# Padding the 48-row matmuls of the gram stage to 128 rows with zeros

## The chip, the cores and the metric

The program runs on one core of one Trainium2 chip, as one launch. The metric is device microseconds (us) of the whole program; lower is better. Times of the stages are read from one profiled execution.

## What is computed

The reference is a chain of four layers on an image `x` of 4 x 48 x 256 x 256 float32, each adding to its input what it computes from a group-normalised copy. Only the first layer matters here:

```python
qkv = conv1x1(gn(x), qkv_w)              # 48 -> 144 channels
qkv = depthwise3x3(qkv, dw_w, pad=1)
q, k, v = split(qkv)                     # each [b, 1, 48, h*w]
attn = softmax(l2norm(q) @ l2norm(k).T * temperature)   # 48 x 48 for each b
x = x + conv1x1(attn @ v, proj_w)
```

The attention matrix of each image needs only the products of the 96 q and k channels over all pixels, a 96 x 96 gram matrix. Layers two and three are sweeps over rows and columns, layer four a gated network with an 8 x 8 Fourier filter. In the gated stage the products at L1800 and L1801 load `hid_a` or `hid_c` (128 rows) and stream `w_out[:, 0]` or `w_out[:, 1]`; rows 0 to 63 of `hid_c` are cleared at L1867 and never written again, and those of `w_out[:, 1]` are zero in the input (L2208 to L2210).

## The kernel before, in words

`build` runs stages (`Phase`) one after another; at the end of each stage all engines meet, so nothing of one stage runs beside the next. The first stages are: `correlation_phase` (the correlations of the image with itself at small shifts, 48 x 48 each, left in the tiles `first` and `second`), `norm_phase` (the group norm's scale and shift of every image), `gram_phase` (the stage that is changed), `taps_phase`, `attention_phase` and `value_phase`.

`gram_phase` (L1330) makes the gram matrices of the four images, B = 4, with C = 48 channels and HID = 96 q and k channels. All its tiles are float32. Its engines do this:

- SyncE loads the border pixels into `edge`, the weights into `w2`, `dw2`, `dw1`, and moves the upper half of the correlations to partitions 0 to 47 (`low`, `odd`).
- GpSimd clears `ring` (L1380), one memset. ScalarE then writes the normalised border into it (L1387), four activations, and later copies the ring's products out of PSUM, once as they are and once negated (L1396, L1397).
- VectorE makes the taps (L1405, L1407), then for every image the corrected correlations `corr` (L1413 to L1420), and then for every image in turn the scaled taps (L1425, L1426), the copy of the first product `u` (L1428), the copy of its transpose (L1430, L1431) and the copy of the finished gram matrix (L1433).
- TensorE works through four rounds, one for each image b, in this fixed order: the border products `ring_of(b)` (L1448, 30 matmuls: `ring` of 48 rows and 86 or 128 columns is loaded, `taps` of 48 rows and 96 columns streams); the products of `corr` and `scaled` (L1460, 18 matmuls of 48 rows); five transposes (L1466); ten products of the transposed with the scaled taps and ten of the negated with the plain border (L1476, L1477, L1479), all into one PSUM tile.

In the trace each of these float32 matmuls stands as two instructions, so 60 for a ring and 36 for L1460. The waits between the engines are semaphores: TensorE waits for `made` (the taps), `normed` (the border of the image), `corrected` and `weighted` ahead of L1460, `copied` ahead of the transposes, and `turned_out` and `ring_out` ahead of the last group.

Of the kernel before, what the change touches and what calls it, by code (L numbers as in the profile page):

```python
# [20 lines left out]
ACT = mybir.ActivationFunctionType  # L21
ALU = mybir.AluOpType
AX_X = mybir.AxisListType.X

B, C, H, W = 4, 48, 256, 256
C2 = 2 * C
# [10 lines left out]
HID = 96  # L37
# [1074 lines left out]
REACH = 3  # L1112
# [3 lines left out]
SPAN = 5 * C  # L1116
SIDE = 2 * C
# [206 lines left out]
TAPS2 = 5  # L1324
# [5 lines left out]
def gram_phase(nc, p, first, second, scale, shift, gram):  # L1330
# [7 lines left out]


    with Phase(nc, "qk") as ph:  # L1340
        taps, pairs = ph.sb("taps", [C, 9, HID]), ph.sb("pairs", [C2, TAPS2, HID])
        w2, dw2 = ph.sb("w2", [C2, HID]), ph.sb("dw2", [C2, TAPS2, HID])
        dw1 = ph.sb("dw1", [C, 9, HID])
        scaled = [ph.sb(f"scaled{k}", [C, 9, HID]) for k in range(2)]
        scaled2 = [ph.sb(f"scaled2{k}", [C2, TAPS2, HID]) for k in range(2)]
        low = ph.sb("low", [C, B, REACH, SPAN])
        odd = ph.sb("odd", [C, B, REACH - 1, SPAN])
        corr = ph.sb("corr", [C, B, REACH, SPAN])
        edge = ph.sb("edge", [C, B, 4, W])
        ring = ph.sb("ring", [C, B, 4, W + 4])  # L1350
        u = [ph.sb(f"u{k}", [HID, 9 * C]) for k in range(2)]
        turned = [ph.sb(f"turned{k}", [C2, TAPS2, HID]) for k in range(2)]
        out = [ph.sb(f"out{k}", [128, len(BORDER), HID]) for k in range(2)]
# [7 lines left out]
        cleared, made, summed = ph.sem("cleared"), ph.sem("made"), ph.sem("summed")  # L1361
        corrected, weighted, normed = ph.sem("corrected"), ph.sem("weighted"), ph.sem("normed")
# [4 lines left out]
        @block.sync  # L1367
        def _(sp):
            sp.dma_start(edge[:, :, :, :], p["x_ring"]).then_inc(edge_in, 16)
            for j in range(2):  # L1370
                half = slice(C * j, C * j + C)
                sp.dma_start(w2[half], p["qk_w"][half]).then_inc(loaded, 16)
                sp.dma_start(dw2[half], p["qk_dw"][j:j + 1].to_broadcast([C, TAPS2, HID])).then_inc(loaded, 16)
                sp.dma_start(dw1[:, j:9:2], p["qk_dw"][j:j + 1, 0:TAPS2 - j].to_broadcast([C, TAPS2 - j, HID])).then_inc(loaded, 16)
            sp.dma_start(low[:, :, :, :], first[C:C2]).then_inc(moved, 16)
            sp.dma_start(odd[:, :, :, :], second[C:C2, :, :, C:C + SPAN]).then_inc(moved, 16)

        @block.gpsimd
        def _(pool):
            nc.gpsimd.memset(ring[:, :, :, :], 0.0).then_inc(cleared, 1)  # L1380

        @block.scalar
        def _(act):
            act.wait_ge(cleared, 1)
            act.wait_ge(edge_in, 16)
            for b in range(B):
                nc.scalar.activation(ring[:, b, :, 2:2 + W], edge[:, b], ACT.Identity, bias=shift[0:C, b:b + 1],  # L1387
                                     scale=scale[0:C, b:b + 1]).then_inc(normed, 1)
            for b in range(B):
                act.wait_ge(ringed, 2 * b + 2)  # L1390
                if b >= 2:
                    act.wait_ge(folded, b - 1)
                for i, j, n in ((0, 5, EDGES[0][1]), (5, 6, EDGES[0][1]), (6, 10, FLANKS[0][1])):
                    k = i % HALF_BORDER
                    s = pr[i // HALF_BORDER][0:n, k * HID:(k + j - i) * HID].rearrange("p (t n) -> p t n", n=HID)
                    nc.scalar.copy(out[b % 2][0:n, i:j], s)  # L1396
                    last = nc.scalar.mul(minus[b % 2][0:n, i:j], s, -1.0)  # L1397
                last.then_inc(ring_out, 1)

        @block.vector  # L1400
        def _(dve):
            v = nc.vector
            dve.wait_ge(loaded, 96)
            for t in range(9):
                v.tensor_tensor(taps[:, t], w2[0:C], dw1[:, t], ALU.mult)  # L1405
            for t in range(TAPS2):
                ins = v.tensor_tensor(pairs[:, t], w2[:, :], dw2[:, t], ALU.mult)  # L1407
            ins.then_inc(made, 1)
            dve.wait_ge(moved, 32)
            down, side, rest = slice(1, REACH), slice(0, SIDE), slice(SIDE + C, SPAN)  # L1410
            for b in range(B):
                hi = first[0:C, b]
                v.tensor_copy(corr[:, b, 0, side], low[:, b, 0, side])  # L1413
                v.scalar_tensor_tensor(out=corr[:, b, 0, SIDE:SIDE + C], in0=hi[:, 0, SIDE:SIDE + C], scalar=0.5,
                                       in1=low[:, b, 0, SIDE:SIDE + C], op0=ALU.mult, op1=ALU.add)
                v.tensor_tensor(corr[:, b, 0, rest], hi[:, 0, rest], low[:, b, 0, rest], ALU.add)
                v.tensor_tensor(corr[:, b, down], hi[:, down], low[:, b, down], ALU.add)
                v.tensor_tensor(odd[:, b], odd[:, b], second[0:C, b, :, 0:SPAN], ALU.add).then_inc(summed, 1)
                dve.wait_ge(summed, b + 1)
                v.tensor_tensor(corr[:, b, down], corr[:, b, down], odd[:, b], ALU.add).then_inc(corrected, 1)  # L1420
            dve.wait_ge(made, 1)
            for b in range(B):
                if b >= 2:
                    dve.wait_ge(folded, b - 1)
                v.tensor_scalar(scaled[b % 2][:, :, :], taps[:, :, :], scale[0:C, b:b + 1], None, ALU.mult)  # L1425
                v.tensor_scalar(scaled2[b % 2][:, :, :], pairs[:, :, :], scale[:, b:b + 1], None, ALU.mult).then_inc(weighted, 1)  # L1426
                dve.wait_ge(mixed, b + 1)
                v.tensor_copy(u[b % 2][:, :], pu[b % 2][0:HID, 0:9 * C]).then_inc(copied, 1)  # L1428
                dve.wait_ge(turning, b + 1)
                v.tensor_copy(turned[b % 2][:, 0:4], pt[0:C2, 0:4 * HID].rearrange("p (t n) -> p t n", n=HID))  # L1430
                v.tensor_copy(turned[b % 2][0:C, 4], pt[0:C, 4 * HID:5 * HID]).then_inc(turned_out, 1)  # L1431
                dve.wait_ge(folded, b + 1)
                v.tensor_copy(gram[:, b, :], pg[b % 2][0:HID, 0:HID]).then_inc(taken, 1)  # L1433
# [638 lines left out]
def build(nc, p, out):  # L2072
# [5 lines left out]
    with Phase(nc, "all") as ph:  # L2078
# [6 lines left out]
        with Phase(nc, "l0") as l0:  # L2085
            gram = l0.sb("gram", [HID, B, HID])
            with Phase(nc, "cr") as cr:
                first, second = cr.sb("first", [C2, B, REACH, SPAN]), cr.sb("second", [C2, B, REACH - 1, SPAN + C])
                correlation_phase(nc, p, stats, group_avg, first, second)
                norm_phase(nc, stats, group_avg, scale, shift)  # L2090
                gram_phase(nc, p, first, second, scale, shift, gram)
            w_v = [l0.sb(f"w_v_{q}", [k, B, len(TILES6) // 2, C], F32R) for q, k in WEIGHTS]
            with Phase(nc, "vt") as vt:
                p["v_taps"] = vt.sb("v_taps", [C, len(TILES6), C2])
                taps_phase(nc, p)
                attention_phase(nc, p, gram, w_v)
            value_phase(nc, p["x"], scale, shift, w_v, dram["x1"], stats)
# [130 lines left out]
```

## Time and profile before

| | us |
|---|---|
| median of 3 runs | 9964.94 (9964.52 to 9971.9) |
| the profiled execution's own time | 9950.86 |
| its span, first to last instruction | 9948.9 |
| what lies around the span | 2.0 |
| mean granted TensorE clock over the span | 0.964 |

The profile names a tile by its stage and its name: `qk_` is `gram_phase`, `co_` the correlations, `va_` the value stage, `du_` and `rl_` the sweeps, `kn_` the kernels, `gf_` the gated stage, `fi_` the filter. PE is TensorE's matmuls, PEld its weight loads, DVE VectorE, ACT ScalarE, POOL GpSimd. A form such as `48*128 48x96` is a matmul whose loaded operand has 48 rows and 128 columns and whose streamed operand has 48 rows and 96 columns. [...]

### The profile page before, as it was taken

How to read it: one execution, taken by the hardware profiler on the slowest of the kernel's cores; microseconds unless marked ns; L12 is line 12 of the kernel's file. 1: busy time of each engine (PE TensorE's matmuls, PEld its weight loads, DVE VectorE, ACT ScalarE, POOL GpSimd, SP SyncE). 2: the span in 40 equal slices, each digit the busy share in tenths (PEclk: the TensorE clock that was granted, in tenths of full speed). 3: DMA queues.
4: the chain of work that ended last, by engine and by line, in shares of the span. 5: the costliest groups of instructions: out<-in, count | busy, mean ns of one | idle time of the engine just before them, and what ended most of it. 6: DMA issues, size and time to landing. Idle time of an engine off the chain costs nothing. (4 is left out here: it accounts for less than half of the span.)

```text
span 9948.9 us, 201608 instructions
## 1 busy us (share of the span) xinstructions
PE 9313.7 (94%) x67960; PEld 8650.2 (87%) x67960; DVE 7576.8 (76%) x17507; ACT 3784.7 (38%) x3827; POOL 4816.3 (48%) x4443
## 2 busy tenths in 40 slices
PE   6999789998999899997999989988599999999989
PEld 5999756668999899997999989988599999999954
DVE  7778256666888688997888868878589888889844
ACT  2323155542235400442225510277555555555510
POOL 3555043434555455775555545656355454555500
PEclk9999699998999999998999999999799999999999
DMA  6553078777845555686865555499667677767679
GB/s 203 173 167 120 9 176 201 196 183 147 177 133 177 165 177 177 207 272 149 177 146 171 178 168 179 164 285 294 143 100 102 102 103 103 104 98 107 99 270 360
DMA packets 1175324, 1657.09 MB, mean 167 GB/s; under 512 B 828986, under 2 KB 1076096, under 8 KB 1105536
## 3 DMA queue, kind: packets, MB, share of 16 engines
q1 hardware_dynamic: 1174752, 1649.95, 64.9%
q8 instruction: 299, 4.90, 0.2%
q14 instruction: 273, 2.24, 0.1%
HBM read 845.92 MB, written 578.81 MB: 143 GB/s over the span
## 5 line engine op out<-in xcount | busy, mean ns | idle before, releaser
L273 PE MATMUL du_sum<-du_high,sw_down_high 96*96 96x256 f32 x6132 | 1080.9, 285 | 70.1 <-DVE du_high L320 42.8
L273 PE MATMUL du_sum<-du_low,sw_down_high 96*96 96x256 f32 x6132 | 1115.8, 290 | 0.2
L273 PE MATMUL du_sum<-du_high,sw_down_low 96*96 96x256 f32 x6132 | 1073.4, 283 | 1.5 <-issue 1.5
L730 POOL TENSOR_TENSOR rl_wide<-rl_wide,rl_state 96x512 f32<-96x512 f32 x510 | 843.7, 1654 | 384.6 <-ACT rl_state L644 384.6
L1817 PE MATMUL gf_four<-gf_full_high,l_w_hid_full_high 128*128 128x256 f32 x3072 | 883.5, 288 | 48.2 <-DMA gf_left<-gf_full_high 44.9
L273 PEld LDWEIGHTS du_sum<-du_high,sw_down_high 96*96 96x96 f32 x6132 | 825.5, 164 | 78.0 <-DVE du_high L320 44.7
L331 POOL TENSOR_TENSOR du_low<-du_lines,du_high 96x128 fp32r<-96x128 f32 (+1 forms) x1024 | 617.2, 603 | 565.8 <-DVE du_lines L321 565.8
L974 POOL TENSOR_TENSOR gf_full_low<-gf_sums,gf_full_high 96x2080 fp32r<-96x2080 f32 x128 | 596.1, 4657 | 592.5 <-DVE gf_hid_a L1905 587.6
L1817 PE MATMUL gf_four<-gf_full_low,l_w_hid_full_high 128*128 128x256 f32 x3072 | 869.0, 283 | 9.6 <-ACT gf_full_low L927 9.6
L331 POOL TENSOR_TENSOR rl_low<-rl_lines,rl_high 96x128 fp32r<-96x128 f32 (+1 forms) x1024 | 616.7, 602 | 532.9 <-DVE rl_lines L321 532.9
L1817 PE MATMUL gf_four<-gf_full_high,l_w_hid_full_low 128*128 128x256 f32 x3072 | 872.4, 284 | 0.0
L1817 PE MATMUL gf_four<-gf_left,l_w_hid_left_twice 128*128 128x256 f32 x3072 | 870.5, 283 | 0.0
L1817 PE MATMUL gf_four<-gf_left,l_w_hid_left_low 128*128 128x256 f32 x3072 | 869.1, 283 | 0.0
L331 POOL TENSOR_TENSOR du_low<-du_state,du_high 96x128 fp32r<-96x128 f32 x1020 | 615.2, 603 | 518.7 <-DVE du_state L321 518.7
L968 POOL TENSOR_TENSOR gf_sums<-gf_block 96x520 f32<-96x520 f32 x512 | 602.7, 1207 | 544.2 <-DVE gf_hid_a L1905 535.9
L273 PEld LDWEIGHTS du_sum<-du_high,sw_down_low 96*96 96x96 f32 x6132 | 827.9, 164 | 1.6 <-issue 1.6
L273 PEld LDWEIGHTS du_sum<-du_low,sw_down_high 96*96 96x96 f32 x6132 | 792.8, 163 | 36.9 <-issue 1.1
L436 ACT COPY du_wide<-du_state 96x512 f32<-96x512 f32 x510 | 622.6, 1221 | 510.1 <-DVE du_state L321 510.1
L637 ACT COPY rl_sum<-rl_lines 96x512 f32<-96x512 f32 x510 | 325.7, 639 | 1195.5 <-DVE rl_lines L321 1195.5
L1283 POOL TENSOR_TENSOR co_low<-co_raw,co_high 128x2880 fp32r<-128x2880 f32 x64 | 509.1, 7955 | 516.4 <-ACT co_high L1275 516.4
L1301 PE MATMUL co_x_rest<-co_high,co_pair 128*96 128x432 f32 x2048 | 709.8, 360 | 0.0
L974 POOL TENSOR_TENSOR va_full_low<-va_block,va_full_high 96x1300 fp32r<-96x1300 f32 x128 | 384.7, 3025 | 556.3 <-ACT va_full_high L916 556.3
(232 smaller groups left out, 25952.1 us busy)
## 6 DMA issues: line engine op xcount, KB each, us to landing
co_raw<-in_x_chunks SPq DMA_DIRECT2D x64, 1728.0 KB, 7.0
du_wide<-x SPq DMA_DIRECT2D x64, 1536.0 KB, 20.7
up<-du_wide SPq DMA_DIRECT2D x128, 768.0 KB, 12.3
down<-du_lines SPq DMA_DIRECT2D x28, 3072.0 KB, 27.5
right<-rl_lines SPq DMA_DIRECT2D x28, 3072.0 KB, 19.3
rl_wide<-up SPq DMA_DIRECT2D x32, 2048.0 KB, 8.6
rl_wide<-x SPq DMA_DIRECT2D x32, 2048.0 KB, 16.5
x<-rl_wide SPq DMA_DIRECT2D x32, 2048.0 KB, 11.0
```

Source lines behind the costliest of these rows:

```text
L273: mm = self.nc.tensor.matmul(self.half_line(r, c), w[0:kk, k, :], x[0:kk, (r - 1) % RING, 2 * c:2 * c + 2, k:k + PAIRS], start=(n == 0 and ...
L331: self.nc.gpsimd.tensor_tensor(self.low_of(r, 2 * c, nb), state[:, 0:nb], self.high_of(r, 2 * c, nb), ALU.subtract)\
L436: nc.scalar.copy(result(k, r), by_sub_block(state[:, (TURN + r) % DEPTH])).then_inc(placed, 1)
L637: nc.scalar.copy(ch.line(t), lines[n % 2][:, at].rearrange("p b n -> p (b n)")).then_inc(ch.filled, 1)
L730: nc.gpsimd.tensor_tensor(at, at, by_sub_block(row), ALU.add).then_inc(placed, 1)
L968: last = g.tensor_tensor(self.sums4[:, 4 * t:4 * t + 4, :], d[x], d[y], op)
L974: g.tensor_tensor(self.full["low"][u % self.slots][0:C2, :, :], rows, self.full["high"][u % self.slots][0:C2, :, :], ALU.subtract).then_in ...
L1283: nc.gpsimd.tensor_tensor(low[n % SPLITS][:, :, :], raw[n % RAW_TILES][:, 1:NR, :], high[n % SPLITS][:, 1:NR, :], ALU.subtract)\
L1301: nc.tensor.matmul(s[0:C2, 0:REACH * (hi - lo)], w, high[:, y:y + REACH, lo:hi], start=begin and at == a, stop=end and at == a + 1)
L1817: mm = nc.tensor.matmul(four[tile][t // 2][:, (t % 2) * HN:(t % 2 + 1) * HN], w[0:k, t, 128 * tile:128 * tile + 128], px[0:k, 4 * t + 2 * ...
```

## The change

The four tiles that feed the 48-row matmuls (`taps`, `scaled`, `corr`, `ring`) get 128 partitions. GpSimd clears all of them, and the other engines write partitions 0 to 47 only, so the added 80 rows stay zero in both operands. The matmul lines themselves are not edited, as they take whole tiles; each now has 128 rows. Semaphore `cleared` counts the memsets, and ScalarE and VectorE wait for theirs before they write.

```diff
-        taps, pairs = ph.sb("taps", [C, 9, HID]), ph.sb("pairs", [C2, TAPS2, HID])
+        taps, pairs = ph.sb("taps", [128, 9, HID]), ph.sb("pairs", [C2, TAPS2, HID])
...
-        scaled = [ph.sb(f"scaled{k}", [C, 9, HID]) for k in range(2)]
+        scaled = [ph.sb(f"scaled{k}", [128, 9, HID]) for k in range(2)]
...
-        corr = ph.sb("corr", [C, B, REACH, SPAN])
+        corr = ph.sb("corr", [128, B, REACH, SPAN])
...
-        ring = ph.sb("ring", [C, B, 4, W + 4])
+        ring = ph.sb("ring", [128, B, 4, W + 4])
...
         def _(pool):
+            nc.gpsimd.memset(taps[:, :, :], 0.0).then_inc(cleared, 1)
             nc.gpsimd.memset(ring[:, :, :, :], 0.0).then_inc(cleared, 1)
+            for b in range(B):
+                nc.gpsimd.memset(corr[:, b], 0.0).then_inc(cleared, 1)
+            for k in range(2):
+                nc.gpsimd.memset(scaled[k][:, :, :], 0.0).then_inc(cleared, 1)
...
-            act.wait_ge(cleared, 1)
+            act.wait_ge(cleared, 2)
...
-                nc.scalar.activation(ring[:, b, :, 2:2 + W], edge[:, b], ACT.Identity, bias=shift[0:C, b:b + 1],
+                nc.scalar.activation(ring[0:C, b, :, 2:2 + W], edge[:, b], ACT.Identity, bias=shift[0:C, b:b + 1],
...
             dve.wait_ge(loaded, 96)
+            dve.wait_ge(cleared, 1)
             for t in range(9):
-                v.tensor_tensor(taps[:, t], w2[0:C], dw1[:, t], ALU.mult)
+                v.tensor_tensor(taps[0:C, t], w2[0:C], dw1[:, t], ALU.mult)
...
             for b in range(B):
+                dve.wait_ge(cleared, 3 + b)
                 hi = first[0:C, b]
...
-                v.tensor_tensor(corr[:, b, down], corr[:, b, down], odd[:, b], ALU.add).then_inc(corrected, 1)
+                v.tensor_tensor(corr[0:C, b, down], corr[0:C, b, down], odd[:, b], ALU.add).then_inc(corrected, 1)
...
-                v.tensor_scalar(scaled[b % 2][:, :, :], taps[:, :, :], scale[0:C, b:b + 1], None, ALU.mult)
+                if b < 2:
+                    dve.wait_ge(cleared, 2 + B + b + 1)
+                v.tensor_scalar(scaled[b % 2][0:C, :, :], taps[0:C, :, :], scale[0:C, b:b + 1], None, ALU.mult)
```

## Rows read from the trace of the kernel before

**Rows 1.** The page: the busy time of each engine.
```profile
PE 9313.7 (94%) x67960; PEld 8650.2 (87%) x67960; DVE 7576.8 (76%) x17507; ACT 3784.7 (38%) x3827; POOL 4816.3 (48%) x4443
```

**Rows 2.** Stretches, TensorE alone: us, PE busy (x), PEclk, DMA share, GB/s.
```profile
1070.50:1194.80 124.30, 116.46 (x584) 0.50 0.01 2
...
1276.70:1281.70 5.00, 4.95 (x12) 0.50 0.63 131
...
2282.48:2288.70 6.22, 6.22 (x29) 0.50 1.14 177
...
7110.00:7115.10 5.10, 5.10 (x32) 0.50 0.02 3
...
9507.70:9511.30 3.60, 3.56 (x18) 0.56 0.00 0
9511.30:9513.20 1.90, 1.87 (x16) 0.94 0.00 0
```

**Rows 3.** Groups by form, TensorE, gram stage: the 48-row matmuls.
```profile
L1460 PE MATMUL qk_pu<-qk_corr,qk_scaled 48*96 48x144 f32 x144 | 35.5, 445 | 1.8 <-DVE qk_scaled L1426 1.8
L1448 PE MATMUL qk_pr<-qk_taps,qk_ring 48*86 48x96 f32 x144 | 24.2, 364 | 14.8 <-DVE qk_pairs L1407 14.8
L1448 PE MATMUL qk_pr<-qk_taps,qk_ring 48*128 48x96 f32 x96 | 21.3, 417 | 0.0
```

**Rows 4.** Timeline, gram stage: start us, us, what [idle before]; first and third round.
```profile
1070.53 11.18 PE L1448 MATMUL qk_pr<-qk_taps,qk_ring 48*86 48x96 f32 x60 [14.76 <-DVE qk_pairs L1407]
...
1082.87 0.45 DVE L1426 TENSOR_SCALAR qk_scaled<-qk_pairs,all_scale 96x480 f32<-96x480 f32 x1
...
1083.47 8.92 PE L1460 MATMUL qk_pu<-qk_corr,qk_scaled 48*96 48x144 f32 x36 [1.76 <-DVE qk_scaled L1426]
...
1133.64 11.17 PE L1448 MATMUL qk_pr<-qk_taps,qk_ring 48*86 48x96 f32 x60
...
1154.14 2.08 PE L1466 MATMUL qk_pt<-all_ident,qk_u 96*96 96x96 f32 x10 [0.69 <-DVE qk_u L1428]
...
1157.03 0.63 PE L1476 MATMUL qk_pg<-qk_scaled,qk_turned 96*96 96x96 f32 x2 [0.81 <-DVE qk_turned L1431]
...
1164.16 11.17 PE L1448 MATMUL qk_pr<-qk_taps,qk_ring 48*86 48x96 f32 x60
```

**Rows 5.** Timeline: matmuls of the second ring, and of the gated stage's end.
```profile
1109.60 4.68 PE L1448 MATMUL qk_pr<-qk_taps,qk_ring 48*128 48x96 f32 x21
...
9509.22 0.63 PE L1800 MATMUL gf_px_sum<-gf_w_out,gf_hid_a 128*128 128x96 f32 x2
9509.65 0.64 PE L1801 MATMUL gf_px_sum<-gf_w_out,gf_hid_c 128*128 128x96 f32 x2
...
9512.34 0.39 PE L1801 MATMUL gf_px_sum<-gf_w_out,gf_hid_c 128*128 128x96 f32 x2
9512.56 0.39 PE L1800 MATMUL gf_px_sum<-gf_w_out,gf_hid_a 128*128 128x96 f32 x2
```

**Rows 6.** The tile gf_hid_c: who clears half of it (xcount: ns, starts, forms).
```profile
L1867 DVE MEMSET gf_hid_c<- x2: 912/912/912, 7137.0 to 7138.1; 64x1024 f32 x2
```

**Rows 7.** Waits in the gram stage: TensorE's queue between two groups of rounds.
```profile
PEld qk_pr L1448 <- issue: 0.5, 3, 0.2
```

**Rows 8.** Stretches, all engines: us, PE, PEld, DVE, ACT, POOL busy (x), PEclk, DMA share, GB/s.
```profile
6459.50:6463.20 3.70, 1.90 (x17) 1.67 (x16) 2.02 (x5) 3.34 (x5) 1.18 (x1) 1.00 1.16 416
6463.20:6466.60 3.40, 3.40 (x19) 3.40 (x18) 2.38 (x6) 3.40 (x6) 2.58 (x3) 0.53 0.83 214
...
9553.80:9597.00 43.20, 40.45 (x102) 19.14 (x103) 18.58 (x45) 2.54 (x5) 0.00 (x0) 1.00 0.96 368
```

**Rows 9.** Timeline, start of the gram stage: the clearing and what uses it.
```profile
1057.17 3.56 POOL L1380 MEMSET qk_ring<- 48x4160 f32 x1 [31.18 <-POOLq L56]
...
1065.67 4.63 ACT L1387 ACTIVATE qk_ring<-qk_edge,all_shift,all_scale 48x1024 f32<-48x1024 f32 x4 [9.60 <-DMA qk_edge<-in_x_ring]
1068.04 1.60 DVE L1405 TENSOR_TENSOR qk_taps<-qk_w,qk_dw 48x96 f32<-48x96 f32 x9 [11.57 <-DMA qk_dw<-in_qk_dw]
```

More of the change, by code:

```diff
@@ L1411, in _ @@
             for b in range(B):
+                dve.wait_ge(cleared, 3 + b)
                 hi = first[0:C, b]
-                v.tensor_copy(corr[:, b, 0, side], low[:, b, 0, side])
-                v.scalar_tensor_tensor(out=corr[:, b, 0, SIDE:SIDE + C], in0=hi[:, 0, SIDE:SIDE + C], scalar=0.5,
+                v.tensor_copy(corr[0:C, b, 0, side], low[:, b, 0, side])
+                v.scalar_tensor_tensor(out=corr[0:C, b, 0, SIDE:SIDE + C], in0=hi[:, 0, SIDE:SIDE + C], scalar=0.5,
                                        in1=low[:, b, 0, SIDE:SIDE + C], op0=ALU.mult, op1=ALU.add)
-                v.tensor_tensor(corr[:, b, 0, rest], hi[:, 0, rest], low[:, b, 0, rest], ALU.add)
-                v.tensor_tensor(corr[:, b, down], hi[:, down], low[:, b, down], ALU.add)
+                v.tensor_tensor(corr[0:C, b, 0, rest], hi[:, 0, rest], low[:, b, 0, rest], ALU.add)
+                v.tensor_tensor(corr[0:C, b, down], hi[:, down], low[:, b, down], ALU.add)
                 v.tensor_tensor(odd[:, b], odd[:, b], second[0:C, b, :, 0:SPAN], ALU.add).then_inc(summed, 1)
                 dve.wait_ge(summed, b + 1)
-                v.tensor_tensor(corr[:, b, down], corr[:, b, down], odd[:, b], ALU.add).then_inc(corrected, 1)
+                v.tensor_tensor(corr[0:C, b, down], corr[0:C, b, down], odd[:, b], ALU.add).then_inc(corrected, 1)
             dve.wait_ge(made, 1)
```

## The prediction, made before the changed kernel was run

> **What bounds the kernel now.** I read the page's busy times first: TensorE is busy for 94% of the span [rows 1], so any stage in which it works is likely to be its own. Then stretches of the trace around the edit. [...] The timeline shows what a round is made of. The third goes from 1133.64 to 1164.16, 30.52 us, of which TensorE stands idle for 0.69 and 0.81 us at the two hand-overs to VectorE (before the transposes and before the last group) [rows 4]; 29.0 us are matmuls.
>
> **Why the clock is low, and whether rows matter.** A stream of the value stage (128 rows) rose to the high level after 5.0 us at 0.50, one of the sweep (96 rows) after 6.2, one of the kernels stage (96 rows, float32 with 96 columns as in the gram stage) after 5.1, and the last of the gated stage (128 rows, float32) after 3.6 [rows 2]. The gram stage is as dense as they are: its border products and L1460 are two unbroken streams of 11.2 and 8.9 us in the first round [rows 4], and the clock never moved. What sets them apart is 48 rows. The rest of a round, with 86 to 128 rows, is broken by the hand-overs. So I read: a dense stream of 48 rows doesn't lift the clock, one of 96 or 128 rows does, in some 5 us.
>
> **Do zero rows count?** In half of the gated stage's last matmuls, those with `hid_c`, 64 of the 128 rows are zero in both operands: VectorE clears them once [rows 6] and `w_out` has zeros there. They alternate with full ones, and the clock still rose. Counting only rows with data they would average 96 rows in a stream that is also slowed by its 128-column loads. It is the nearest row there is, and it has the very shape of the padded border products, `128*128 128x96`. I take it that zero rows count.
>
> **Does a matmul with 128 rows take longer?** At 0.50 the gated stage's take 0.43 us for two [rows 5]. The ring's with 48 rows and the same columns: 21 in 4.68 us, less one drain of 0.42 [rows 3, 5], 0.213 each. The same. At the high clock two take 0.22 us [rows 5], 0.52 of the low time. I use 0.52 for all of the stage: one microsecond of matmuls at low becomes 0.52, a gain of 0.48.
>
> **The sum.**
>
> - Rounds two to four. 29.0 x 0.48 = 13.9 us each if all is at high. The last matmul's drain at each hand-over shrinks less, so I take 13.5; 12.5 if a tenth of the work didn't scale. Three rounds: 40.5.
> - Round one. The border products start low and rise after some 5 us, ending near 1079 in place of 1081.7. It gains nothing: L1460 waits for VectorE's scaled taps, which end at 1082.87 + 0.45 = 1083.32 [rows 4], by a chain that no clock shortens. TensorE, idle for 1.76 us there now, will be idle for 4 to 5, and I expect the clock to fall again: in the sweep 1.8 us without work in 3.7 were enough [rows 8]. What follows is 8.92 us of L1460, 2.08 of transposes and about 7.1 for the last group (1157.03 to 1164.16 in round three), 18.1 x 0.48 = 8.7. L1460 starts low; the four rises above took 3.6 to 6.2 us [rows 2], 5.0 on average, and each low microsecond forfeits 0.48: 2.4. Round one: 6.3.
> - Between two rounds TensorE goes from 128-row to 48-row matmuls, and its queue shows 0.17 us, three times [rows 7]. I expect that to go with the change of height: 0.5.
> - Hand-overs. The transposes lie between two stops, so for 3 us TensorE is fed about a third of the time. In the sweep the clock fell behind a stretch with work for 1.90 of 3.70 us; in 43.2 us of the filter, with 2.8 us of idle time spread out, it stayed high [rows 8]. So a hand-over can cost the clock in some rounds, by how it falls. Then the last group and the next ring's start run low, some 6.6 us, forfeiting 3.2. I take 0.7 such falls over the stage: 2.2. None gives 0; one in every round 12 (the last has no ring behind it).
> - Clearing. POOL's `ring` takes 3.56 us for 4160 elements a row [rows 9], 0.86 ns each. The new memsets are 864 + 4 x 720 + 2 x 864 elements a row: 4.7 us. POOL would end at 1065.6. The `taps` memset goes first, so `ring` is clear at 1061.5, and ScalarE starts only at 1065.67 (the border's landing); VectorE's taps wait for weights until 1068.04 [rows 9], `corr` and the scaled taps come later still. Even if 128 partitions cost 128/48 of the price, `ring` would be clear at 1068.7 and its first image written by 1069.9, before TensorE starts at 1070.53; so this costs nothing. If the cover went, 4.7 us would show.
> - VectorE's seven new waits find their semaphore raised. Behind them is the chain to 1083.32; I put 0.3 us on it, between 0 and 1.
>
> Sum: 6.3 + 40.5 + 0.5 - 2.2 - 0.3 = 44.8, so 45 us. The profiled execution took 9950.86 us, 2.0 of it outside the span: it would take 9906. The median of the runs is 9964.94, 14 us above it, and the same difference gives 9920, my forecast. The stages behind start at the low clock now and would then too.
>
> **Rivals.**
>
> - **Nothing changes: it isn't rows.** [...] For it: nothing here shows a stream with 80 of 128 rows zero in every matmul. Against: the half-zero stream rose. Time: 9965, chance 0.09.
> - **The clock falls at every hand-over.** The streams of 128 rows lift it, the transposes drop it, four times. Without any fall the sum is 44.8 + 2.2 = 47; 47 - 12 = 35: 9930. For it: a third of the time fed, over 3 us. Against: the streams on both sides are dense, and single stops of up to 0.8 us are short. Chance 0.13; inside my range.
> - **Slower: the high matmul costs more.** The padded matmuls are 144 + 96 + 144 = 384 instructions [rows 3]. If a load or stream of 128 rows took longer than one of 48 and the clock stayed low, each 0.052 us more would be 20 us, and from there on the kernel is measurably slower; at the 0.01 us that equal readings can hide it is 4 us, 9969. For it: nothing. Against: 0.213 on both sides. Chance of over 20 us: 0.01.
>
> **How the numbers follow.** The clock rises and mostly holds, my forecast: 0.77; with the rival of every fall 0.90. About 0.2%, 20 us, is what a measurement of this kernel can tell from no change. All rising cases but a few give 33 us or more, so faster 0.90, same 0.09, slower 0.01. Bounds of the mechanism: 33 us (every fall, 12.5 a round would take off 3 more but not both at once) to 51 (no fall, the clock surviving the first stop: + 2.4, 13.9 a round: + 1.2, and no falls: + 2.2). That is 9914 to 9932; the medians move by up to 8 us between runs, and the profiled one lay 14 below, so 9903 to 9940. What is left out is mainly the rival of no change.
>
> **What would show it.** PEclk 1.00 in most of the stage, first within 7 us of the first ring's start; the ring's pair of instructions at 0.22 us; rounds of 17 us where 30.5 stood; the stop before L1460 in round one at 4 to 5 us and a low stretch behind it; the stage's TensorE work in 77 to 82 us; all later stages unchanged. PEclk at 0.50 throughout would prove me wrong, and so would a high clock with rounds above 22 us.

## The result

The changed kernel takes 10012.97 us in the median of 5 runs (9998.83 to 10015.12), the kernel before 9964.52 in five: the ratio is 1.0046, 95% interval [1.0031, 1.0061]. It is slower by 48 us where 45 us less were forecast, so the forecast missed in sign. The profiled execution took 9998.83 us with a span of 9996.6.

The gram stage did what was forecast. Stretches of the changed kernel, TensorE alone (us, PE busy (x), PEclk, DMA share, GB/s), against the first of [rows 2]; PEclk is the share of TensorE's full clock that was granted, so 0.50 is half of it:

```profile
1069.80:1145.80 76.00, 66.02 (x584) 0.94 0.02 3
```

The stage's TensorE work takes 75.9 us in place of 124.2, at a mean granted clock of 0.94. Its timeline, first and third round, to be read beside [rows 4] (the lines have moved: L1448, L1460, L1466 and L1476 of the kernel before are L1457, L1469, L1475 and L1485 here):

```profile
1069.84 8.80 PE L1457 MATMUL qk_pr<-qk_taps,qk_ring 128*86 128x96 f32 x60 [15.05 <-DVE qk_pairs L1413]
1082.51 6.29 PE L1469 MATMUL qk_pu<-qk_corr,qk_scaled 128*96 128x144 f32 x36 [3.87 <-DVE qk_scaled L1435]
...
1112.08 5.81 PE L1457 MATMUL qk_pr<-qk_taps,qk_ring 128*86 128x96 f32 x60
1117.73 4.58 PE L1469 MATMUL qk_pu<-qk_corr,qk_scaled 128*96 128x144 f32 x36
1123.00 1.21 PE L1475 MATMUL qk_pt<-all_ident,qk_u 96*96 96x96 f32 x10 [0.70 <-DVE qk_u L1437]
1125.02 0.41 PE L1485 MATMUL qk_pg<-qk_scaled,qk_turned 96*96 96x96 f32 x2 [0.81 <-DVE qk_turned L1440]
...
1128.83 5.81 PE L1457 MATMUL qk_pr<-qk_taps,qk_ring 128*86 128x96 f32 x60
```

The third round is 16.75 us long, was 30.52. The two hand-overs are idle for 0.70 and 0.81 us as before. The clearing lies where it was put. `ring` is clear at 1060.5 us, 4.4 us before ScalarE writes the first border at 1064.94, and all of it is done at 1064.6, before VectorE writes its first tap at 1067.34:

```profile
1056.19 0.82 POOL L1380 MEMSET qk_taps<- 128x864 f32 x1 [31.20 <-POOLq L56]
1056.95 3.57 POOL L1381 MEMSET qk_ring<- 128x4160 f32 x1
1060.45 2.62 POOL L1383 MEMSET qk_corr<- 128x720 f32 x4
1063.01 1.58 POOL L1385 MEMSET qk_scaled<- 128x864 f32 x2
```

So where did it go? Stretches by stage, VectorE alone (us, DVE busy (x), PEclk, DMA share, GB/s): the gram stage with the taps, the stage of the down sweep of layer one (down over the rows and back up), and that of layer two:

```profile
1055.93:1154.73 98.80, 25.48 (x87) 0.85 0.15 22
...
2205.51:3387.87 1182.36, 914.19 (x2555) 0.98 0.64 160
...
4562.31:5843.10 1280.79, 913.74 (x2555) 0.94 0.59 148
```

The same three in the kernel before:

```profile
1056.91:1203.91 147.00, 25.49 (x87) 0.50 0.10 15
...
2251.37:3438.66 1187.29, 914.22 (x2555) 0.98 0.64 159
...
4613.08:5795.23 1182.15, 914.11 (x2555) 0.98 0.64 160
```

The gram stage gives 48.2 us; the down sweep of layer two, 3400 us later and not touched by the diff, costs 98.6. The other stages are within 5 us of before. In that sweep VectorE does the same work (913.7 us busy, 914.1 before), so it stands idle longer. Its waits in the stretch 4700 to 5250 us (us in total, times, longest):

```profile
DVE du_high L320 <- issue: 88.7, 12, 11.1
PEld du_sum L273 <- DVE du_high L320: 80.6, 12, 10.7
DVE du_high L320 <- PE du_sum L273: 79.4, 202, 1.2
```

The first row has no counterpart before: twelve times VectorE waits for nothing that the profile shows, 88.7 us in all, and TensorE waits for VectorE. The timeline of VectorE shows one pair of them:

```profile
4821.09 0.41 DVE L321 TENSOR_TENSOR du_lines<-du_sum,du_wide 96x256 f32<-96x256 f32 x1
4825.36 0.42 DVE L320 TENSOR_TENSOR du_high<-du_sum,du_wide 96x256 fp32r<-96x256 f32 x1 [3.86 <-issue]
4825.70 0.41 DVE L321 TENSOR_TENSOR du_lines<-du_sum,du_wide 96x256 f32<-96x256 f32 x1
4826.15 0.29 DVE L324 TENSOR_TENSOR du_low<-du_lines,du_high 96x128 fp32r<-96x128 f32 x1
4837.32 0.42 DVE L320 TENSOR_TENSOR du_high<-du_sum,du_wide 96x256 fp32r<-96x256 f32 x1 [10.89 <-issue]
```

The pairs come six times, some 87 us apart, which is one turn of the sweep's loop (32 rows). Each costs the stops, 14.8 us in this pair, and some low-clock time behind them (PEclk is 0.50 from 4837.3 to 4844 us). The trace also tells where in the loop they stand. A turn holds 64 instructions of L320; 128 of them have started ahead of the first pair, 192 ahead of the second. So the first stop of a pair lies exactly where VectorE jumps back to the start of the loop, and the loop (`dve.Fori(1, NB // 2)`, seven turns) jumps back six times. The transfers of the stretch 4700 to 5250 us tell more. Of queue 14, which the profile marks as instruction:

```profile
q14 instruction: 31, 0.25, 0.2%
```

In the same stretch of the sweep before (4751 to 5301 us) there are 5 such packets:

```profile
q14 instruction: 5, 0.04, 0.0%
```

Three of the five packets of a turn fall into the 17 us of its pair of stops. On the page of the whole program the queue has 304, before 273:

```profile
span 9996.6 us, 201618 instructions
PE 9286.0 (93%) x67960; PEld 8618.5 (86%) x67960; DVE 7562.7 (76%) x17507; ACT 3785.3 (38%) x3827; POOL 4821.4 (48%) x4450
...
q14 instruction: 304, 2.48, 0.1%
```

The program has 10 instructions more than before: 7 are POOL's memsets, and 3 go with VectorE's new waits, as the kernel below without these waits has 7 more in all. The two turns from 4821 to 4995 us have five packets each, and the stage of the sweep has 43, before 13. The theory, my inference from packets and stops that come together: three more instructions ahead of the loop moved it to a place in VectorE's program at which every jump back waits for instructions. The rival: the stops come from the shift in time (everything after the gram stage starts 49 us sooner) or from what the new stage leaves behind.

### The profile page after: what moved, and what is told of

It is laid out like the page before. It is cut to its first block and busy times, and to the rows that moved or that the text cites. A ratio compares the mean times of both kernels' runs of the same rounds, so it can differ in the third digit from the quotient of the medians.

```text
span 9996.6 us, 201618 instructions
## 1 busy us (share of the span) xinstructions
PE 9286.0 (93%) x67960; PEld 8618.5 (86%) x67960; DVE 7562.7 (76%) x17507; ACT 3785.3 (38%) x3827; POOL 4821.4 (48%) x4450
## 5 line engine op out<-in xcount | busy, mean ns | idle before, releaser
L273 PE MATMUL du_sum<-du_high,sw_down_high 96*96 96x256 f32 x6132 | 1088.2, 286 | 146.6 <-DVE du_high L320 119.6
L320 DVE TENSOR_TENSOR du_high<-du_sum,du_wide 96x256 fp32r<-96x256 f32 x1024 | 430.9, 421 | 358.1 <-PE du_sum L273 186.5
## 6 DMA issues: line engine op xcount, KB each, us to landing
right<-rl_lines SPq DMA_DIRECT2D x28, 3072.0 KB, 19.4
```

The lines of the kernel that those rows point to most:

```text
L273: mm = self.nc.tensor.matmul(self.half_line(r, c), w[0:kk, k, :], x[0:kk, (r - 1) % RING, 2 * c:2 * c + 2, k:k + PAIRS], start=(n == 0 and ...
L320: self.nc.vector.tensor_tensor(view(self.high_of(r, 2 * c, 2)), total, row_in, ALU.add).then_inc(self.rounded[c], 1)
```

## The experiments

**The placement alone, without the change.** The kernel before, with n small memsets of VectorE at the end of the gram stage:

```diff
+        spare = ph.sb("spare", [C2, 3])
...
                 v.tensor_copy(gram[:, b, :], pg[b % 2][0:HID, 0:HID]).then_inc(taken, 1)
+            for j in range(3):
+                v.memset(spare[:, j:j + 1], 0.0)
```

For n = 3:

> The kernel before with three one-column memsets of VectorE added at the end of the gram stage (0.2 to 0.3 us of work, onto a spare tile), so that VectorE's program is three instructions longer ahead of the sweeps, as it is in the changed kernel. Theory, code placement: the down sweep of layer two shows six stops of some 10.9 and six of some 3.9 us ahead of VectorE's L320 with nothing released, as in the changed kernel, and the program takes 9965 + 97 = 10062 us with the gram stage as before at 124 us. Rival, the shift in time: the stops come because the sweeps start 49 us sooner, or from what the new stage leaves behind; then nothing changes here and it takes 9965.

Measured: 10070.89 us against 9969.28 for the kernel before, run beside it, ratio 1.0100 [1.0083, 1.0117]. The gram stage is as before (146.6 us), the down sweep of layer two takes 1282.2 us. VectorE's wait, longest row of the sweep:

```profile
DVE du_high L320 <- issue: 89.6, 12, 11.2
```

So three instructions that clear three columns bring the whole loss, at the same six turns, with nothing of the change in place and the gram stage as long as ever. The rival falls here, and twice more below, in kernels whose gram stage is as short as the changed one's and whose sweeps show no stops.

**The change with VectorE's program as long as before.** SyncE waits for the clearing in VectorE's place (and GpSimd clears `ring` last, which ScalarE waits for):

```diff
         def _(sp):
             sp.dma_start(edge[:, :, :, :], p["x_ring"]).then_inc(edge_in, 16)
+            sp.wait_ge(cleared, 1)
...
+            sp.wait_ge(cleared, 1 + B + 2)
             sp.dma_start(low[:, :, :, :], first[C:C2]).then_inc(moved, 16)
...
             dve.wait_ge(loaded, 96)
-            dve.wait_ge(cleared, 1)
...
-                dve.wait_ge(cleared, 3 + b)
...
-                if b < 2:
-                    dve.wait_ge(cleared, 2 + B + b + 1)
```

> The changed kernel with VectorE's new waits taken away and SyncE waiting for the clearing instead, ahead of the weight loads and of the move of low and odd (ring is cleared last), so that VectorE's program is as long as before the change. Theory, code placement: no stops in the sweep, the gram stage about 47 us shorter (corr starts some 1.6 us later), 9918 us. Rival: as it has the same gram stage and the same shift, the stops stay, 10014.

Measured: 9921.23 us, ratio 0.9955 [0.9938, 0.9971]. No stops in the sweeps, the gram stage with the taps 100.8 us and both down sweeps as before:

```profile
1065.34:1166.13 100.79, 25.49 (x87) 0.84 0.15 22
...
2216.87:3400.28 1183.41, 914.07 (x2555) 0.98 0.64 160
...
4575.10:5758.30 1183.20, 913.96 (x2555) 0.98 0.64 160
```

This is the gain that the forecast was about, 48 us, once the placement is undone.

**Other lengths.** Twelve memsets more in the changed kernel, which makes VectorE's program fifteen longer than before:

> The changed kernel with twelve one-column memsets of VectorE added at the end of the gram stage. Theory, code placement: twelve instructions more move the loop of the down sweep past the bad place, the stops go, and what the faster gram stage gives is left: 9965 - 49 + 1 = 9917 us. Rival, the shift in time or what the new stage leaves behind: the twelve memsets change nothing but 1 us, and it takes 10014.

Measured: 10027.56 us, 1.0062 [1.0046, 1.0079]. I had it wrong: the stops left layer two and came in layer one, where the same loop is built a second time. Its down sweep takes 1282.2 us, that of layer two 1185.0. VectorE's waits in it:

```profile
DVE du_low L324 <- issue: 67.2, 6, 11.5
...
DVE du_high L320 <- issue: 22.2, 6, 3.9
```

The theory stands, but this loop is in the program twice, and each has its own bad place: that of layer two at three more instructions, that of layer one at fifteen. The kernel before with twelve:

> The kernel before with twelve one-column memsets of VectorE at the end of the gram stage. Theory, code placement: past the bad place, no stops, 9966 us. Rival, that any longer program of VectorE brings the stops: 10060.

Measured: 9980.37 us, 1.0008 [0.9998, 1.0017], no stops in either sweep. Twelve is a good length for the sweeps, so the changed kernel with nine memsets, which with the three for its waits makes twelve, should be too:

> The changed kernel with nine one-column memsets of VectorE at the end of the gram stage: VectorE's program is then twelve instructions longer than before the change, as in the kernel before with twelve, which showed no stops. Theory, code placement: no stops in either down sweep, the gram stage at 99 us from its start to the next stage's, 9969 - 48 = 9921 us. Rival, that the stops belong to the changed stage whenever VectorE carries more instructions: stops of some 15 us for each turn of a loop, 10015 or above.

Measured: 9918.99 us, 0.9960 [0.9946, 0.9974], no stops, sweeps of 1184.0 and 1184.7 us. This run tells the most, as it adds instructions to a slow kernel and makes it faster: from 1.0046 to 0.9960 of the kernel before, some 86 us. The length is not good everywhere, though. In the value stage VectorE runs a loop of three turns (`dve.Fori(0, B - 1)`), which jumps back twice, and now it stands idle there twice behind "issue":

```profile
DVE va_w_full_high L1709 <- issue: 4.6, 2, 2.5
```

Between 1250 and 2180 us queue 14 has 46 packets in this kernel and 45 in those with 8, 12 and 15 instructions more, against 35 or 36 in the changed kernel, in the kernel before with up to 3 more, and with SyncE's waits. The idle time there is 3 to 6 us in all. Three more kernels, executed once each, bound the bad place of layer two:

> The kernel before with one memset more. The kernel before has no stops, with three memsets more it has them in layer two. Theory: the loop's last instructions cross a fixed place of the program by one to three instructions; with one more I give an even chance that the stops are there already, all six of full length (10.9 us) or none. Rival, that the loss grows with the number of instructions: a third of the 97 us.

> The kernel before with two memsets more. Theory: stops of full length or none, and if one more memset had them, this one has them too: 10062 or 9965. Rival, a loss that grows with the number: 65 us.

> The kernel before with eight memsets more, between three (stops in layer two) and twelve (none). [...] If there are stops, they are all in layer two and of full length, 10062; if not, 9966.

With one 9959.25 us, with two 9963.12, without stops; with eight 10060.64, the down sweep of layer two 1284.0 us. So the loss does not grow with the number: nothing up to two, all of it at three. With eight there is one stop in each turn in place of two:

```profile
DVE du_high L320 <- issue: 90.5, 6, 15.4
```

Of the lengths tried, 0, 1, 2 and 12 more are good for both sweeps, 3 and 8 are bad in layer two, 15 in layer one.

**Rows and the clock.** The kernel with SyncE's waits, with 96, then with 64 in place of 128 partitions in the four tiles:

> The changed kernel with SyncE's waits (9921 us) and 96 in place of 128 rows. Theory, rows set whether a dense stream lifts the clock, and zero rows count: 96 rows lifted it in the sweeps, in unbroken streams; the border products at 96 rows with gaps may not, L1460's do. Rounds of 17 to 24 us, the gram stage 5 to 25 us longer than with 128, 9926 to 9946. Rival, only the full height of the array lifts it in this stage: 9969.

> The same with 64 rows. Theory, rows in proportion: too few, as 80 rows of the filter's first products left the clock low; granted clock 0.50 throughout, rounds of 30.5 us, 9969. Rival, that any added rows or the clearing itself bring the gain: 9921.

96 rows: 9922.21 us, 0.9964 [0.9950, 0.9978]. 64 rows: 9970.1 us, 1.0010 [1.0000, 1.0020]. TensorE's stretch of the gram stage (us, PE busy (x), PEclk, DMA share, GB/s), with 96 rows:

```profile
1077.00:1159.70 82.70, 71.73 (x583) 0.86 0.03 4
```

The same with 64 rows:

```profile
1081.00:1205.60 124.60, 116.17 (x584) 0.50 0.02 3
```

And with 128 rows (SyncE's waits alone):

```profile
1078.80:1156.90 78.10, 65.81 (x584) 0.92 0.03 4
```

With 64 rows the clock stays at 0.50 and a round takes 30.5 us, though everything is cleared and waited for in the same way; so it is the height that lifts it. With 96 rows it is lifted nearly as well, and the two times can't be told apart. The filter's first products, of 80 rows, ran for 3.75 us at 0.50 in the kernel before (at 9532.19 us), and the clock rose 6.4 us after their start, behind products of 128 rows; one stream of 96 rows took 6.2 us as well [rows 2], so this doesn't tell whether 80 rows lift it. Padding the border products alone:

```diff
-                        last = mm(pu[b % 2][0:HID, 3 * C * to:3 * C * (to + 1)], scaled[b % 2][:, 3 * sy + sx, :],
-                                  corr[:, b, to - sy, C * (2 - sx):C * (5 - sx)], start=(i == 0), stop=(i == 3 * to + 2))
+                        last = mm(pu[b % 2][0:HID, 3 * C * to:3 * C * (to + 1)], scaled[b % 2][0:C, 3 * sy + sx, :],
+                                  corr[0:C, b, to - sy, C * (2 - sx):C * (5 - sx)], start=(i == 0), stop=(i == 3 * to + 2))
```

> The same with 128 rows for the border products alone; L1460 multiplies over 48 rows again (corr and scaled are still cleared). Theory: the border products lift the clock each round, L1460 lets it fall within a few us and the last group doesn't lift it again; a gain of 10 to 22 us of the 48, so 9947 to 9959. Rival, once high it stays high under any dense stream: 9925.

Measured: 9934.25 us, 0.9969 [0.9960, 0.9979], 24 us gained where I expected 10 to 22. The stage's TensorE work takes 98.1 us, the clock is at 0.69. Its second round:

```profile
1111.29 7.41 PE L1455 MATMUL qk_pr<-qk_taps,qk_ring 128*86 128x96 f32 x60
1118.62 4.65 PE L1467 MATMUL qk_pu<-qk_corr,qk_scaled 48*96 48x144 f32 x36
1123.97 1.40 PE L1473 MATMUL qk_pt<-all_ident,qk_u 96*96 96x96 f32 x10 [0.70 <-DVE qk_u L1435]
1126.18 0.63 PE L1483 MATMUL qk_pg<-qk_scaled,qk_turned 96*96 96x96 f32 x2 [0.81 <-DVE qk_turned L1438]
```

The 48-row products (L1460 of the kernel before, L1467 here) run all through at the high clock, in 4.65 us where 128 rows take 4.58, so at this clock the height cost these products no time. The clock falls at 1124.8 us, in the transposes, and in rounds three and four again within 1 us of the end of this stream (1145.3 and 1165.8 us). In the changed kernel the same hand-overs come behind a stream of 128 rows, and the clock stays high in all three rounds. So padding the border products alone brings about half of the gain. That a 48-row stream holds the clock is not shown: in the changed kernel the clock stayed high about as long while TensorE did nothing, from 1078.64 to 1082.51 us:

```profile
1078.00:1082.50 4.50, 0.64 (x6) 1.00 0.00 0
```

**The stop in round one.** The kernel with SyncE's waits, and VectorE's scaled taps of the first image right behind its `corr` (`weigh(b)` stands for the two instructions that make the scaled taps of image b):

```diff
                 v.tensor_tensor(corr[0:C, b, down], corr[0:C, b, down], odd[:, b], ALU.add).then_inc(corrected, 1)
+                if b == 0:
+                    dve.wait_ge(made, 1)
+                    weigh(0)
```

> The changed kernel with SyncE's waits and VectorE's work of the gram stage in another order: the scaled taps of the first image right behind its corr, then corr of the other three; no instruction more or less. Theory: the stop of TensorE ahead of L1460 in round one (4 to 7 us in the runs so far) and the low stretch behind it go, the gram stage is 5 to 9 us shorter than its 100.8, 9914 us, and there are no stops in the sweeps. The difference to 9921 is below what the times can tell; the trace shows it. Rival: VectorE comes late with u of round one, as the other three corr are ahead of it, and the stop only moves: the stage stays at 100.8.

Measured: 9910.11 us against 9975.96, ratio 0.9935 [0.9921, 0.9948]. The stop is gone:

```profile
1078.97 8.66 PE L1462 MATMUL qk_pr<-qk_taps,qk_ring 128*86 128x96 f32 x60 [14.94 <-DVE qk_pairs L1414]
...
1087.46 4.58 PE L1474 MATMUL qk_pu<-qk_corr,qk_scaled 128*96 128x144 f32 x36
```

Round one takes 22.6 us (26.2 with SyncE's waits alone), but in this execution the clock fell for 6.8 us at two hand-overs (round two: 19.4 us in place of 16.8), so the stage is only 1.4 us shorter, 99.4. The two intervals overlap, [0.9921, 0.9948] and [0.9938, 0.9971], so whether the 3.6 us of round one are worth anything in the median is not shown by the times. I had expected a stage shorter by 5 to 9 us.

## Why the prediction was wrong

Its sum for the stage came near: 44.8 us forecast, 48.3 measured. What failed is the step on VectorE's seven new waits: "Behind them is the chain to 1083.32; I put 0.3 us on it, between 0 and 1." I priced them as time on the chain behind them; as such they cost nothing that the trace shows. But three instructions more came with them, and these, by their place in the program, cost 98.6 us in a sweep that starts 3400 us later. With it fell "all later stages unchanged". The only rival that was slower had the wrong mechanism: a matmul of 128 rows took no longer than one of 48 (L1460's at the high clock, 286 and 283 ns). No rival had a loss outside of the stage.

- **The clock.** The border products rose in round one, high from 1075.9 us on, 6.1 us after their start; forecast some 5. In the other kernels with 128 or 96 rows there it took 3.1 to 6.0. Zero rows count, as only they differ between 64 rows (0.50 over the stage) and 96 or 128 (0.86 and 0.92). That 48 rows don't lift it has better support than the prediction gave: from round two on the border products and L1460 of the kernel before are one unbroken stream of 20 us, all at 0.50.
- **Rounds two to four.** Forecast 13.5 us each, measured 30.5 - 16.8 = 13.7.
- **Round one.** Forecast a gain of 6.3 us and a stop of 4 to 5; measured 32.6 - 25.5 = 7.1 and a stop of 3.87. The low stretch behind it was 3.4 us, I had taken 5.0. The clock fell only at 1082.7 us, as TensorE took up work again.
- **Hand-overs.** I had taken 0.7 falls of the clock, the profiled execution has none (76.0 us at 0.94). They do occur: one with SyncE's waits (low for the last 3.3 us of the stage), two each in the kernels with nine memsets and with early scaled taps; what decides in which round is not shown. The rival of a fall at every hand-over is not what happened in any kernel with both products at 128 rows.
- **Height and drains.** At the high clock a product of L1460 with 128 rows takes 286 ns and its weight load 163, with 48 rows 283 and 160. The queue's 0.17 us between two rounds is gone from the timeline, as forecast.
- **The clearing.** Forecast 8.3 us of POOL, measured 8.6, all of it hidden.
- **The sum.** 48.3 us of TensorE's time in the stage, forecast 45, and so 75.9 us for its work, just under the 77 to 82 named as a sign; the kernel with SyncE's waits gains these 48 us in the whole (0.9955), the changed one gives them back twice over.

What stands beside the stops: instruction packets in queue 14 are 31 in the slow stretch, 30 in that of the kernel before with three memsets, 5 in that of SyncE's waits. The first stop of each turn stands at the jump back to the loop's start, in six jumps of six, the stops are 3.9 and 10.9 us or one of 15.4, and they go with the packets. I had read VectorE's loops in the code, and asked of no instruction where it would push them. That the place moves with the number of instructions ahead of it, is bad at three and good at twelve, was measured; that a jump back at such a place waits for instructions which have to be brought again is my reading of packets and stops that come together, and was not shown; nor was which instruction of the loop makes a place bad.

Not settled: how wide a bad place is (four to seven, nine to eleven, thirteen and fourteen more were not tried), why a turn has a second stop a few instructions behind the first at three more and not at eight, and whether there are such places for the loops of the other engines. GpSimd's program was seven instructions longer and showed no stop; those of ScalarE and TensorE did not get longer.

## What to carry to other kernels

Before a change is priced, count the instructions that it adds to each engine ahead of its loops: three instructions for waits cost 98 us here, nine memsets more gave back 86. When a stage that the diff doesn't touch gets slower, look for idle time released by "issue" at every jump back of a loop (88.7 us in twelve stops here), and for instruction packets (31 where 5 stood); then add or remove a few harmless instructions before you believe in either version. Where a dense matmul stream of few rows stays at half the clock, zero rows are worth a try: here the streams of 48 rows stayed at 0.50, and with 64 rows the stage's clock was 0.50 too, with 96 it was 0.86, with 128 0.92.

## What was not expected of the hardware

- The same loop of VectorE, at a place three instructions further on, stops at each of its six jumps back with nothing released: 98.6 us, 16 us each, and 31 instruction packets where 5 stood.
- Unbroken streams of 48 rows left the clock at 0.50 for 20 us, and a 48-row stream of 4.65 us ran at the high clock all the same where 128-row matmuls had lifted it just before; it fell behind each of them.
- Cleared rows of both operands counted for the granted clock: it rose 6.1 us into a stream in which 80 of 128 rows are zero.
